# Slots 9 and 10: statistics and norm of the next front tile at the end of the slot, behind the scan

## The edit

In slots 9 and 10 alone, the statistics of the next front tile move on VectorE from ahead of the low part of the MLP's input (which itself stands ahead of the rotation and the scan) to the very end of the slot's list. On GpSimd `root_w` of that tile moves behind the scan's carry and behind the root of the next MLP stage, ahead of the bias of the next middle tile. On ScalarE the norm of that tile stays where it was in slot 9 (behind `middle_out`, ahead of the final features) and moves behind `middle_out` in slot 10. TensorE's list is the same.

```diff
--- before.py
+++ after.py
@@ -605,7 +605,7 @@
                 if n == 2:
                     for q in after(fronts_of(1)[1]):
                         root_w(0, q)
-                for f in fr[:1]:
+                for f in fr[:1] if n not in (MID, BACK) else []:
                     for q in after(f):
                         root_w(0, q)
                 if n == MID:
@@ -622,6 +622,9 @@
                     carry(m)
                 if mlp_of(n + 1) is not None:
                     root(1, mlp_of(n + 1))
+                if n in (MID, BACK):
+                    for q in after(fr[0]):
+                        root_w(0, q)
                 if n + 1 > MID:
                     bias(middle_of(n + 1))
 
@@ -853,12 +856,14 @@
                     prep_out("W1", 3)
                 if n == 4:
                     prep_out("W2", 3)
-                for f in fr[:1] if n > 1 else []:
+                for f in fr[:1] if n > 1 and n not in (MID, BACK) else []:
                     norm_ahead(f)
                 for f in fr[1:]:
                     front_both(f)
                 if mid is not None and n > MID:
                     middle_out(mid)
+                if n in (MID, BACK):
+                    norm_ahead(fr[0])
                 if w is not None:
                     weight_out(w)
                 if g is not None:
@@ -1208,7 +1213,7 @@
                         weight_lo(before)
                     if n == 2:
                         front_stats(fronts_of(1)[1])
-                    for f in fr[:1]:
+                    for f in fr[:1] if n < MID else []:
                         front_stats(f)
                 before = final_of(n - 1)
                 if before is not None:
@@ -1222,7 +1227,7 @@
                     weight_lo(before)
                 if g is not None:
                     stats(2, g)
-                if not filling(n):
+                if n > BACK:
                     for f in fr[:1]:
                         front_stats(f)
                 if c is not None:
@@ -1260,6 +1265,8 @@
                     stats(1, mlp_of(n + 1))
                 if c is not None and not filling(n):
                     add_mlp(c)
+                if n in (MID, BACK):
+                    front_stats(fr[0])
 
         @block.tensor
         def _(pe):
```

## What the kernel has to compute

```python
def body(h, p):                                   # 4 layers, h is [2, 2048, 128]
    y = silu(layernorm(h, l1w, l1b))
    y = sconv(y, pr + 1j * pi, lr + 1j * li)      # complex linear recurrence along the tokens
    h = h + y * scl
    y = layernorm(h, l2w, l2b)
    y = silu(einsum('bld,fd->blf', y, w1) + b1_)  # 128 -> 512
    y = einsum('blf,df->bld', y, w2) + b2_        # 512 -> 128
    return h + y
...
h = einsum('blv,dv->bld', _layernorm(x), Win) + bin
h = scan(body, h)
x = x + einsum('bld,vd->blv', layernorm(h, lnl_w, lnl_b), Wout) + bout
x = x + einsum('bsi,oi->bso', _layernorm(x), dequant(packed, scales) + w_ortho)
```

## Baseline

| | |
|---|---|
| median of 3 runs | 864.18 us (862.12 to 864.27) |
| the profiled execution: time, span | 861.87 us, 860.1 us |
| busy share: TensorE, VectorE, ScalarE, GpSimd | 96%, 78%, 57%, 44% |
| chain that ended last, by engine | TensorE 72%, VectorE 12%, ScalarE 6%, issue 5%, GpSimd 4% |
| statistics of the next front tile in slot 10 (VectorE, two passes, aggregate, two small ones) | 202.11 to 203.87 us |
| `root_w` of that tile (GpSimd, 0.94 us and 0.19 us) | 203.96 to 205.16 us |
| norm of that tile (ScalarE, 1.23 us) | from 218.67 us |
| TensorE idle from 178 to 205 us | 0.29 us at 182.13, 1.57 at 196.19 (until VectorE's h, L1122), 0.46 at 200.26 (until x_lo, L1195), 0.72 at 203.98 (until normed, L646) |
| TensorE idle from 205 to 250 us, and in the groups of 300 to 480 us | none of over 0.1 us |

### Its profile

How to read it: one execution, slowest core, us unless ns; L and a number is a source line. 1 busy time by engine, 2 the same in 40 slices (tenths; PEclk the granted TensorE clock), 3 DMA queues, 4 the chain that set the end, 5 groups by cost and what they waited for, 6 DMA issues and landing times.

```text
span 860.1 us, 12552 instructions
## 1 busy us (share of the span) xinstructions
PE 822.5 (96%) x4058; PEld 644.7 (75%) x4058; DVE 670.7 (78%) x1357; ACT 486.7 (57%) x867; POOL 375.9 (44%) x534
## 2 busy tenths in 40 slices
PE   6779899998999999999999999999999999999998
PEld 5757566566788788878888788877777777888886
DVE  6888999999698989888897968788888885544441
ACT  6566766786665666675665666565555555311211
POOL 5888896656344444444344434222222223221210
PEclk9989999999999999999999999999999999999999
DMA  9312222320222211121212211011111111122121
GB/s 329 139 49 79 81 87 65 107 99 1 74 74 74 74 51 67 54 75 56 73 70 74 75 46 37 17 50 50 49 50 50 50 50 49 62 86 98 50 74 49
DMA packets 18709, 61.12 MB, mean 71 GB/s; under 512 B 1939, under 2 KB 3030, under 8 KB 18646
## 3 DMA queue, kind: packets, MB, share of 16 engines
q1 hardware_dynamic: 18596, 60.32, 20.0%
q10 hardware_dynamic: 50, 0.01, 0.0%
HBM read 43.55 MB, written 16.78 MB: 70 GB/s over the span
## 4 chain that ended last, share of the span: by engine, by line
PE 72%; DVE 12%; ACT 6%; issue 5%; POOL 4%; DMA 0%; ACTq 0%; POOLq 0%; DVEq 0%
PE bank L1308 14%; PE bank L1310 14%; PE bank L1309 14%; PE bank L1302 5%; PE bank L1284 3%; PE bank L1375 3%; PE bank L1295 3%; PE bank L1487 2%; PE bank L1527 2%; DVE bn_w L973 2%; ACT normed L646 2%; PE bank L1531 2%; PE bank L1481 2%; PE bank L1482 2%; PE bank L1524 2%
## 5 line engine op out<-in xcount | busy, mean ns | idle before, releaser
L1308 PE MATMUL bank<-w_hi,x_hi 128*128 128x512 f32 x508 | 210.8, 415 | 0.0
L1310 PE MATMUL bank<-w_hi,x_lo 128*128 128x512 f32 x508 | 201.1, 396 | 0.0
L1309 PE MATMUL bank<-w_lo,x_hi 128*128 128x512 f32 x508 | 200.7, 395 | 0.0
L488 POOL TENSOR_TENSOR rstd<-var,minus_half 128x4 f32<-128x4 f32 x72 | 78.3, 1087 | 161.8 <-DVE var L995 157.2
L1003 DVE TENSOR_TENSOR xr<-bank,xr 128x512 f32<-128x512 f32 x128 | 86.4, 690 | 78.5 <-PE bank L1310 78.4
L471 POOL TENSOR_TENSOR rstd_w<-var_w,minus_half 128x1 f32<-128x1 f32 x64 | 50.5, 789 | 206.0 <-DVE var_w L980 205.4
L646 ACT ACTIVATE normed<-bank,shift,rstd 128x128 f32<-128x128 f32 x288 | 107.5, 466 | 13.5 <-POOL shift L491 13.5
L1310 PEld LDWEIGHTS bank<-w_hi,x_lo 128*128 128x128 f32 x508 | 95.7, 188 | 23.3
L637 ACT ACTIVATE xhat<-xr,shift_w,rstd_w 128x1024 f32<-128x1024 f32 x32 | 39.8, 1244 | 127.5 <-POOL shift_w L475 127.5
L1309 PEld LDWEIGHTS bank<-w_lo,x_hi 128*128 128x128 f32 x508 | 96.0, 189 | 18.5
L1308 PEld LDWEIGHTS bank<-w_hi,x_hi 128*128 128x128 f32 x508 | 95.7, 188 | 18.3
(11 more groups left out here) (153 smaller groups left out, 1619.3 us busy)
## 6 DMA issues: line engine op xcount, KB each, us to landing
xr<-in_L_attn_x_dram SPq DMA_DIRECT2D x32, 512.0 KB, 4.1
out_dram<-xr SPq DMA_DIRECT2D x32, 512.0 KB, 2.9
xin<-in_L_attn_x_dram SPq DMA_DIRECT2D x24, 512.0 KB, 3.2
x_first<-in_L_attn_x_dram SPq DMA_DIRECT2D x8, 512.0 KB, 6.6
xr<-in_L_ffn_w_ortho_dram SPq DMA_DIRECT2D x8, 512.0 KB, 3.5
xr<-n_L_ffn_base_packed_dram SPq DMA_DIRECT2D x8, 256.0 KB, 3.8
W_nat<-in_L_attn_W_dram SPq DMA_DIRECT2D x1, 1024.0 KB, 8.6
z<-in_L_attn_Win_dram SPq DMA_DIRECT2D x1, 512.0 KB, 8.2
```

What stands on the lines that cost most here:

```text
L488: nc.gpsimd.tensor_tensor(rstd[:, i, :], var[:, i, :], minus_half[:, :], ALU.pow).then_inc(rstd_ready[i], 1)
L1308: mm(ps, hi, w_h, start=first, stop=False)
L1309: mm(ps, hi, w_l, start=False, stop=False)
L1310: return mm(ps, lo, w_h, start=False, stop=last)
```

## On the chip

New time over old: 1.0053, so slower.

The changed kernel took 868.43 us as the median of 6 runs (866.65 to 868.98), beside 864.22 us before (862.12 to 864.64, 6 runs). The ratio is 1.0053, with a 95% interval of 1.0042 to 1.0065, or 3.6 to 5.6 us more. The profiled execution took 868.52 us (span 866.7 us).

What follows compares the result with a forecast made beforehand. TensorE was taken to bound the kernel, never idle from 205 us on, so lost time is not won back. Sum: 864.2 + 3.4 (slot 9) + 2.0 (slot 10) - 0.3 = 869.3 us, range 866.4 to 871.4.

Steps and rivals of the forecast that it cites:

- The work taken away was hidden: Slot 9, VectorE: removing 1.7 us of statistics ahead of the low part gains nothing; ScalarE's yn ends at 185.78, low part starts 185.87.
- The 0.3 us that the sum gave back for slot 10: Slot 10: at most 0.4 us comes free, on an engine that later idles; the sum subtracts 0.3 us.
- The chain at the end of slot 9: Late statistics, root and norm delay feature writes and token norm (203.4 instead of 199.35); TensorE loses about 3.4 us.
- The root with its shift: GpSimd's step between statistics and ScalarE's norm in both chains, put at 1.2 us.
- The two feature writes: End of slot 9, ScalarE: final-feature writes between the tile's norm and the MLP's token norm, put at 1.4 us.
- The chain at the end of slot 10: From h at 221.0, 1.7 + 1.2 + 1.25 + 1.5 us to normed tokens; transposes end at 227.0, 2.0 us later.
- The late x_lo lies beneath the larger wait: x_lo comes 1.7 us late, but beneath the first chain's wait (end of slot 9), so it adds nothing.
- The way to the other side: Shorter VectorE lists in both slots bring h forward, TensorE's 1.57 and 0.72 us waits shrink, norm's wait falls in idle time: 862.5 us.

## Looking back

### Why the prediction was right

The main cause of the 4.2 us is the place of one instruction in ScalarE's list. (Names: the token norm makes the normalised tokens of the MLP, which TensorE transposes at the start of a slot, behind the matmuls with x_lo; the final features are two writes ahead of it; x_lo is the low part of the input of the 1024x1024 product.) The norm of the next front tile kept its place in slot 9 and moved to the end of slot 10, while its statistics were made at the end of VectorE's slot. At the end of slot 9 it then waited 4.78 us for the root and shift made from them, and the final features and the token norm that TensorE needs stood behind it; at the end of slot 10 it waited 1.85 us. With everything else as changed and only this norm, in both slots, moved behind the mixer's input of the next slot, 1.24 us of the loss was left (864.43 us beside 863.19 before). The statistics' place on VectorE was not what held it alone: with them back in their old place and only root and norm late, the norm still waited 3.73 us, and the kernel took 867.91 us (single times from 865.08 to 868.68). With statistics, root and norm all moved behind what the boundary needs, the kernel took 863.65 us beside 863.14 before.

**The work taken away was hidden: right.** The prediction said that the 1.7 us of statistics ahead of the low part of the MLP's input gave nothing in slot 9, since ScalarE's yn sets the start of that part. In the changed kernel VectorE stood idle in their place (its timeline in slot 9; this execution ran 1.10 us late ahead of everything that was changed, so its starts are compared less 1.10 us):

```profile
182.77 0.69 DVE L1223 TENSOR_TENSOR fin_lo<-yn,fin_hi 128x512 fp32r<-128x512 f32 x1 [1.28 <-ACT fin_hi L883]
...
185.06 0.76 DVE L996 BATCH_NORM_STATS2 bn<-bank 128x6 f32<-128x256 f32 x2 [0.40 <-PE bank L1291]
...
186.97 0.69 DVE L1138 TENSOR_TENSOR yn_lo<-yn,yn_hi 128x512 fp32r<-128x512 f32 x1 [0.87 <-ACT yn_hi L718]
...
190.59 1.28 DVE L1093 TENSOR_TENSOR z<-y,turn 128x512 f32<-128x512 f32 x2
```

Idle for 1.28, 0.40 and 0.87 us, it started the low part at 186.97 and the rotation at 190.59, which less 1.10 us are 185.87 and 189.49, the starts of before to the hundredth. The 0.3 us that the sum gave back for slot 10 was not seen.

**The chain at the end of slot 9: right, a little too large.** It runs from the statistics over GpSimd's root and ScalarE's norm to the token norm, and was put at 3.4 us; with slot 9 alone changed the kernel took 866.18 us, 2.99 above before, and its trace has 3.11 us more from the start of slot 9 to slot 11. In the changed kernel the statistics ended where they were forecast (200.76, less 1.10 is 199.66, for 199.6), and the token norm, forecast to start at 203.4, started at 203.1. Two terms were too large. The root with its shift was put at 1.2 us, and from the end of the statistics to the start of the norm there were 0.96 us (200.76 to 201.72): the root itself took 0.55 us in its new place, for the 0.94 of the row that was used. The two feature writes were put at 1.4 us, and from the end of the norm to the start of the token norm there were 1.23.

**The chain at the end of slot 10: right, with the same term too large.** 2.0 us were forecast; with slot 10 alone changed the kernel took 864.63 us, 1.44 above before, and its trace has 1.70 us more from the start of slot 9 to slot 11. Here root and shift took 0.93 us (227.70 to 228.63) for 1.2, and with that the forecast would have been 1.7 us. Measured one by one, the two chains come to 4.4 us by medians and 4.8 in the traces, for 5.4 forecast; both sums lie within the measured 3.6 to 5.6.

**The late x_lo lies beneath the larger wait: right.** It was put at 1.7 us, which added nothing to the sum. In the changed kernel TensorE did wait for it first, 2.13 us, and for the token norm another 0.57. With ScalarE's norm out of the way the wait for x_lo was still 2.14 us and the one for the token norm was gone: that is the 1.24 us that were left.

**Not foreseen: the clock.** The sum had nothing for it. After the two waits TensorE ran for at least 5.2 us at a granted clock of 0.50 (1.2 GHz). Little of this reached the end, as the mixer's transposes would have waited for ScalarE's norm in any case: it ended at 209.11, and the matmul behind them started at 209.29. Only the first four matmuls behind them, 1.77 us for 1.02, moved the rest by 0.7 us in that execution. How much of it is in the median was not isolated. With slot 9 alone changed, the mean clock from 206 to 211 us was 0.75 and it was back at full speed before those four matmuls; from slot 9 to slot 11 the whole change lost 5.60 us in its trace, slot 9 alone 3.11 and slot 10 alone 1.70, which leaves 0.79 us, as much as the longer fall of the clock explains.

**The way to the other side did not happen.** The strongest way to a faster kernel was put as an earlier h (the small model's state, which TensorE transposes at a slot boundary), through the shorter VectorE list. An earlier h would have needed VectorE to be what its slot waits for ahead of the rotation; the idle times above show that it was not, and TensorE's wait for h stayed at 1.58 us (1.57 before).

That the late norm held all behind it in ScalarE's list is what follows from the Trainium skill, page "PSUM — Partial Sum Buffer", section "Engine vs sequencer instructions", which states that the queues of ScalarE, VectorE and GpSimd are strict FIFO. The trace agrees: ScalarE was idle for 4.78 us, from 196.94 to 201.72, and for the last 2.7 us of them the bank of its next item was already full, by TensorE's transposes at 198.44 to 199.04.

### What to carry to other kernels

When work is moved later on one engine, look up every engine that consumes it, and what stands behind the consumer in its list: the cost is the delay of that neighbour, not the duration of the moved work. Here the work could be moved late for nothing once all its pieces, producer and consumers, stood behind the last thing that the next stage needs. And ask first whether the place it leaves was waited for: here VectorE's freed 1.7 us turned into idle time.

### What the hardware showed

One GpSimd instruction and two of VectorE changed their durations with what ran beside them. GpSimd's one-column root took 0.93 to 0.96 us where it began beside VectorE instructions that read two tensors from SBUF (the rotation; yn_lo, the low part of the MLP's input). It took 0.55 us beside statistics from PSUM (at 200.84 in the changed kernel) and beside x_lo, which has one of its two inputs in PSUM (at 227.78). VectorE's 128x512 fin_lo (the low part of the final features), with both inputs in SBUF, mostly took 0.68 us, but 2.87 us when it was issued 0.02 us behind the start of GpSimd's 2.35 us bias; in the kernel before it took 2.16 us at 200.03, inside a bias from 199.27 to 201.65, and both times it ended 0.54 us behind the bias. x_lo, with one input in PSUM, ran in its usual 0.64 us a piece beside that same bias in the kernel before. This agrees with the Trainium skill, page "SBUF — State Buffer", section "SBUF: two separate sides": VectorE and GpSimd share a pair of ports, and of a GpSimd instruction that reads SBUF and a VectorE instruction with two SBUF inputs, the one that starts first holds the pair to its end and the other is blocked. Two inputs were not needed in one case: VectorE's small variance instruction, with one SBUF input, took 0.94 us at 184.76 in the kernel before, for a median of 0.17, and ended 0.02 us behind a bias. So the order of two lists that share no data can cost a microsecond, as it did when, with only root and norm late, the root no longer stood ahead of the bias in slot 9: fin_lo took the 2.87 us and the slot was 1.02 us longer.
